# Causal masks of attention on VectorE alone, with a new order of calls on four engines

## The diff under test

The third matmul of the diagonal score tiles goes; VectorE adds that mask to the tile in PSUM (`acausal`), and ScalarE's exponentials of those tiles wait for VectorE. In the maxima, the addition of the mask and the reduction become one operation, `tensor_tensor_reduce`, whose second operand is the mask behind up to three blocks of zeros; it scales the sum by -1, takes the minimum, writes the sum back to PSUM and the minimum into the table of maxima. ScalarE loads the table of the gelu function before `feats(t, 0)`, where it loaded it within that call, and `exp_table(t)` stands first in each step. The lists of calls of TensorE, ScalarE and VectorE are reordered.

```diff
-        cm = sb(ctx, [P, 2, P])
+        masks = sb(ctx, [P, 5, P])
+        cm = masks[:, 3:5, :]
+        cmx = masks[:, 0:4, :].rearrange("p a d -> p (a d)")
...
             # TensorE, scores(t, k)
-                m = e.matmul(b[:, 0:n], K2[r][:, jb * P:(jb + 1) * P], Q2[r][:, i0:i0 + n], start=False, stop=not diag)
-                if diag:
-                    m = e.matmul(b[:, 0:P], identB[:], cmB[:, 1, :], start=False, stop=True)
-                m.then_inc(p_sc.up((t, k)), 1)
+                e.matmul(b[:, 0:n], K2[r][:, jb * P:(jb + 1) * P], Q2[r][:, i0:i0 + n], start=False,
+                         stop=True).then_inc(p_sc.up((t, k)), 1)
...
             # ScalarE, scores(t, k)
-                q.wait_ge(*p_sc[t, k])
                 q.wait_ge(*(d_el[t, k - NS] if k >= NS else d_el[t - 1, k + NTL - NS]))
                 q.wait_ge(*p_hop[t - 1, k])
+                q.wait_ge(*(d_sm if jb >= 4 * c else p_sc)[t, k])
...
             # ScalarE, step t
+                exp_table(t)
                 if t == NH:
                     xT(0, 0)
                     xT(1, 1)
-                exp_table(t)
                 scores(t, 0)
...
                 scores(t, 11)
+                hopend(t - 1, 1)
+                gelu_table(t)
+                feats(t, 0)
                 proj(t + 2, 0, 2)
-                hopend(t - 1, 1)
-                feats(t, 0)
-                gelu_table(t)
                 share(t, 0)
+                av(t, 1)
                 proj(t + 2, 1, 3)
-                av(t, 1)
+                mrow(t + 1)
+                hopend(t, 0)
                 gelu2(t - 1)
...
             # VectorE, maxima and masks
-            def causal(t, k):
-                s = bank(k % 2)[:, o:o + P]
-                e.tensor_tensor(s, s, cm[:, 0, :], ALU.add).then_inc(d_cm.up((t, k)), 1)
...
             def smax(t, k):
-                e.tensor_reduce(n[:, c, ib:ib + 1], bank(k % 2)[:, 0:hi - lo], AX.X, ALU.max, negate=True).then_inc(d_max.up((t, k)), 1)
+                s = bank(k % 2)[:, 0:hi - lo]
+                if c == ib // 4:
+                    q.wait_ge(ld["cm"], 16)
+                    q.wait_ge(*d_zero["cm"])
+                    e.tensor_tensor_reduce(s, s, cmx[:, 4 * P - (hi - lo):4 * P], -1.0, FAR, ALU.add, ALU.min,
+                                           accum_out=n[:, c, ib:ib + 1]).then_inc(d_max.up((t, k)), 1)
+                else:
+                    e.tensor_reduce(n[:, c, ib:ib + 1], s, AX.X, ALU.max, negate=True).then_inc(d_max.up((t, k)), 1)
...
+            def acausal(t, k):
+                if t >= NH:
+                    return
+                q.wait_ge(ld["cm"], 16)
+                q.wait_ge(*p_sc[t, k])
+                s = bank(2 + k % 2)[:, 0:P]
+                e.tensor_tensor(s, s, cm[:, 1, :], ALU.add).then_inc(d_sm.up((t, k)), 1)
...
             # VectorE, first half of step t
+                acausal(t, 0)
+                acausal(t, 1)
                 scores(t, 0)
+                acausal(t, 2)
                 smax(t + 1, 0)
                 scores(t, 1)
-                scores(t, 2)
-                scores(t, 3)
-                causal(t + 1, 1)
-                causal(t + 1, 2)
+                acausal(t, 3)
                 smax(t + 1, 1)
+                scores(t, 2)
+                scores(t, 3)
                 smax(t + 1, 2)
+                scores(t, 4)
                 tail(t - 2, 0)
-                share(t - 1, 1)
-                causal(t + 1, 3)
                 smax(t + 1, 3)
-                scores(t, 4)
+                scores(t, 5)
                 smax(t + 1, 4)
                 tail(t - 2, 1)
+                share(t - 1, 1)
                 smax(t + 1, 5)
```

More of the change, by code:

```diff
@@ L24 @@
 BIG = float(2.0 ** 100)
+FAR = 3.0e38
 NH = NB * HA
@@ L147, in program @@
         gb = sb1([P, 2, DH])
-        cmB = sb1([P, 2, P], BF16)
         ini = sb1([P, 2, 66])
@@ L248, in program @@
         maxes = [(t, k) for t in heads for k in (range(NTL) if t == 0 else (0, 1, 2, 3, 4, 5, 6, 7, 8, 9, 11, 10))]
-        maskings = [(t, k) for t, k in maxes if UNITS[k][1] == UNITS[k][0] // 4]
         hops = [(t, k) for t in heads for k in (0, 2, 1, 3, 4, 5, 7, 9, 6, 8, 10, 11)]
@@ L290, in program @@
         a_oft = signal("a_oft", halves)
-        d_zero = signal("d_zero", ["w0d", "WG", "ini", "lw"])
-        d_ident = signal("d_ident", ["R", "B", "cm"])
+        d_zero = signal("d_zero", ["w0d", "WG", "cm", "ini", "lw"])
+        d_ident = signal("d_ident", ["R", "B"])
         d_turn = signal("d_turn", range(4))
@@ L297, in program @@
         d_max = signal("d_max", maxes)
-        d_cm = signal("d_cm", maskings)
+        d_sm = signal("d_sm", [(t, k) for t, k in by_tile if tiles[k][1] >= 4 * tiles[k][0]])
         d_nm = signal("d_nm", heads)
@@ L427, in sync @@
             e.dma_start(WV2[:, :, 0:DH], I["L0_attn_Wv"].rearrange("f (h d) -> f h d", h=HA)).then_inc(ld["wv2"], 16)
-            e.dma_start(cm[:], I["c_causal"].rearrange("a p d -> p a d")).then_inc(ld["cm"], 16)
+            e.dma_start(cm, I["c_causal"].rearrange("a p d -> p a d")).then_inc(ld["cm"], 16)
             for t in range(2):
@@ L680, in scores @@
                 b = bank(2 + k % 2)
-                diag = jb >= 4 * c
                 e.matmul(b[:, 0:n], K1[r][:, jb * P:(jb + 1) * P], Q1[r][:, i0:i0 + n], start=True, stop=False)
-                m = e.matmul(b[:, 0:n], K2[r][:, jb * P:(jb + 1) * P], Q2[r][:, i0:i0 + n], start=False, stop=not diag)
-                if diag:
-                    m = e.matmul(b[:, 0:P], identB[:], cmB[:, 1, :], start=False, stop=True)
-                m.then_inc(p_sc.up((t, k)), 1)
+                e.matmul(b[:, 0:n], K2[r][:, jb * P:(jb + 1) * P], Q2[r][:, i0:i0 + n], start=False,
+                         stop=True).then_inc(p_sc.up((t, k)), 1)
             def av(t, k):
@@ L824, in tensor @@
                     turn(t - 4, 6)
+                scores(t, 1)
                 graph2(t - 1, 9)
                 graph2(t - 1, 6)
-                scores(t, 1)
                 graph2(t - 1, 8)
+                scores(t, 2)
                 smax(t + 1, 0)
-                graph2(t - 1, 10)
                 smax(t + 1, 1)
-                scores(t, 2)
+                av(t, 0)
                 tailT(t - 2, 0)
@@ L837, in tensor @@
                 tailT(t - 2, 1)
-                av(t, 0)
                 smax(t + 1, 2)
@@ L848, in tensor @@
                 scores(t, 5)
-                tail(t - 2, 1)
+                av(t, 1)
+                av(t, 2)
+                scores(t, 6)
+                graph2(t - 1, 10)
                 smax(t + 1, 4)
@@ L852, in tensor @@
                     linear(3, 6)
-                scores(t, 6)
+                tail(t - 2, 1)
+                scores(t, 7)
                 smax(t + 1, 5)
                 projv(t + 1, 0)
-                graph2(t - 1, 11)
[L857 to L864, removed]
+                scores(t, 8)
+                av(t, 3)
+                smax(t + 1, 6)
+                smax(t + 1, 7)
+                scores(t, 9)
+                projv(t + 1, 1)
+                smax(t + 1, 8)
+                smax(t + 1, 9)
+                av(t, 4)
+                graph2(t - 1, 11)
+                scores(t, 10)
                 av(t, 5)
@@ L868, in tensor @@
                     linear(5, 7)
[L869 to L872, removed]
+                scores(t, 11)
+                av(t, 6)
                 graph1(t, 0)
-                scores(t, 11)
                 proj(t + 2, 0, 2)
-                av(t, 6)
                 av(t, 9)
                 av(t, 7)
-                proj(t + 2, 1, 3)
+                av(t, 8)
                 graph2b(t - 1)
@@ L882, in tensor @@
                     qkv(0)
-                av(t, 8)
+                av(t, 10)
                 smax(t + 1, 11)
-                av(t, 10)
                 av(t, 11)
+                proj(t + 2, 1, 3)
+                smax(t + 1, 10)
+                graph1(t, 1)
                 graph2(t, 0)
-                smax(t + 1, 10)
                 graph2(t, 2)
-                graph1(t, 1)
                 graph2(t, 1)
@@ L1234, in scalar @@
                 scores(t, 2)
+                tailT(t - 2, 0)
                 scores(t, 3)
@@ L1237, in scalar @@
                     linear(1, 6)
-                tailT(t - 2, 0)
-                share(t - 1, 1)
-                if t == 0:
-                    linear(2, 7)
                 tailT(t - 2, 1)
@@ L1244, in scalar @@
                 if t == 0:
+                    linear(2, 7)
+                scores(t, 5)
+                share(t - 1, 1)
+                if t == 0:
                     linear(3, 6)
-                scores(t, 5)
                 scores(t, 6)
+                scores(t, 7)
                 projv(t + 1, 0)
+                scores(t, 8)
                 av(t, 0)
-                scores(t, 7)
                 projv(t + 1, 1)
-                scores(t, 8)
+                scores(t, 9)
```

(49 more changed lines are left out.)

## What the kernel has to compute

```python
sim = einsum('bhid,bhjd->bhij', q, k)            # per head 1024 x 1024
sim = where(triu(ones, k=1), -finfo.max, sim)
attn = softmax(sim)
out = einsum('bhij,bhjd->bhid', attn, v)
adj = clip(attn + eye, 0, 1); deg = sum(adj, -1)
feats = v
for l in range(2):
    h = feats @ gnn_w[l] + gnn_b[l]
    feats = gelu(adj @ h / deg + feats)
out = out + feats @ lin_w + lin_b
return layer_norm(out @ Wo)
```

## Where the time went without the edit

| | before |
|---|---|
| time of the profiled execution | 1531.81 us |
| span in the profile | 1530.0 us |
| TensorE, matmuls | 1415.9 us busy, 93% |
| VectorE | 1220.6 us busy, 80% |
| ScalarE | 1007.4 us busy, 66% |
| GpSimd | 365.9 us busy, 24% |
| mean granted TensorE clock | 0.97 |

### Profiler output for the unedited kernel

How to read it: one execution, slowest core, us unless ns; L and a number is a source line. 1 busy time by engine, 2 the same in 40 slices (tenths; PEclk the granted TensorE clock), 3 DMA queues, 4 the chain that set the end, 5 groups by cost and what they waited for, 6 DMA issues and landing times. The chain is left out here.

```text
span 1530.0 us, 29012 instructions
## 1 busy us (share of the span) xinstructions
PE 1415.9 (93%) x9944; PEld 1102.1 (72%) x9944; DVE 1220.6 (80%) x3495; ACT 1007.4 (66%) x2376; POOL 365.9 (24%) x474
## 2 busy tenths in 40 slices
PE   5999999999999999999999999999788999999895
PEld 3677787878887788778777788777456566666663
DVE  6478888878887878878888888885798888887875
ACT  2366666667677677666666666666455787778573
POOL 2022221221122111322222222222233322222211
PEclk8599999999999999999999999999898999999999
DMA  5012211121112111121111211220300000000100
GB/s 134 1 35 49 58 29 32 40 43 29 29 32 50 31 29 32 39 42 29 29 32 34 48 29 29 63 47 1 93 22 18 22 22 18 22 18 22 28 12 21
DMA packets 40668, 53.30 MB, mean 35 GB/s; under 512 B 11678, under 2 KB 23882, under 8 KB 40522
## 3 DMA queue, kind: packets, MB, share of 16 engines
q1 hardware_dynamic: 40522, 51.46, 15.2%
HBM read 9.89 MB, written 1.05 MB: 7 GB/s over the span
## 5 line engine op out<-in xcount | busy, mean ns | idle before, releaser
L1146 ACT ACTIVATE t<-PS 128x512 f32<-128x512 f32 (+3 forms) x384 | 189.0, 492 | 144.5 <-PE PS L685 94.9
L1651 DVE TENSOR_TENSOR t<-t 128x512 fp32r<-128x512 f32 (+3 forms) x384 | 209.7, 553 | 8.8 <-ACT t L1147 5.5
L1634 DVE TENSOR_REDUCE t<-PS 128x1 f32<-128x512 f32 (+3 forms) x384 | 203.7, 550 | 15.9 <-PE PS L656 11.3
L1147 ACT ACTIVATE t<-PS 128x512 fp32r<-128x512 f32 (+3 forms) x384 | 188.5, 491 | 0.0
L735 PE MATMUL PS<-t 128*128 128x512 f32 (+3 forms) x384 | 147.6, 384 | 21.8 <-ACT t L1180 21.6
L656 PE MATMUL PS<-t 128*128 128x512 f32 (+3 forms) x384 | 145.1, 379 | 16.6 <-DMA t<-t 8.0
L1303 ACT ACTIVATE t<-PS,t 128x128 f32<-128x128 f32 x256 | 113.2, 464 | 67.9 <-DVE t L1913 67.9
L1443 POOL TENSOR_TENSOR t<-t 128x256 f32<-128x256 f32 x64 | 39.3, 614 | 482.7 <-DVE t L1671 482.7
L1479 POOL TENSOR_TENSOR t<-t 128x16 f32<-128x16 f32 x32 | 92.8, 2900 | 233.9 <-DVE t L1752 233.9
L682 PE MATMUL PS<-t 128*128 128x512 f32 (+3 forms) x384 | 146.5, 381 | 2.2 <-DMA t<-t 2.2
L683 PE MATMUL PS<-t 65*128 65x512 f32 (+3 forms) x384 | 135.7, 353 | 0.0
(11 more groups left out here) (204 smaller groups left out, 3827.9 us busy)
## 6 DMA issues: line engine op xcount, KB each, us to landing
t<-t SPq DMA_DIRECT2D x184, 128.0 KB, 2.3
t<-t SPq DMA_DIRECT2D x62, 256.0 KB, 3.4
t<-in_c_rot SPq DMA_DIRECT2D x4, 512.0 KB, 5.2
t<-in_L_ffn_wqkv SPq DMA_DIRECT2D x2, 768.0 KB, 6.7
t<-in_L_attn_Wv SPq DMA_DIRECT2D x2, 512.0 KB, 7.4
out<-t SPq DMA_DIRECT2D x4, 256.0 KB, 2.3
t<-in_L_ffn_w SPq DMA_DIRECT2D x2, 341.0 KB
t<-in_L_attn_x SPq DMA_DIRECT2D x2, 256.0 KB, 2.9
```

The costliest lines, as they stand in the source:

```text
L1146: e.activation(Es[:, k % NS, 0:n], b[:, 0:n], ACT.Exp).then_inc(a_es.up((t, k)), 1)
L1147: e.activation(Eh[:, o:o + n], b[:, 0:n], ACT.Exp).then_inc(a_eh.up((t, k)), 1)
L1634: e.tensor_reduce(n[:, c, ib:ib + 1], bank(k % 2)[:, 0:hi - lo], AX.X, ALU.max, negate=True).then_inc(d_max.up((t, k)), 1)
L1651: e.tensor_tensor(El[:, o:o + n], Es[:, k % NS, 0:n], f32(Eh[:, o:o + n]), ALU.subtract).then_inc(d_el.up((t, k)), 1)
```

## Measured

Run time went down by 1.1%.

The changed kernel takes 1512.55 us, the median of four runs (1505.44 to 1515.4), against 1528.64 us before: a ratio of 0.9887, 95% interval [0.9867, 0.9908]. It is faster by 16 us, where 40 us were forecast. The ratios given here are not the quotients of the medians; they differ from them by up to 0.0012.

What follows compares the result with a forecast made beforehand. The prediction took TensorE to set the pace in the head stage. Of the 59.9 us of mask matmuls taken off it, two thirds, 40 us, were counted on, giving 1488 us, with a range from 1466 to 1525 us.

Steps and rivals of the forecast that it cites:

- 40 us were forecast: Whole kernel: two thirds of the mask matmuls' 59.9 us was counted on as gain, 40 us.
- the direction: Whole kernel: faster by over 0.3% had a chance of 0.78, within 0.3% 0.09, slower 0.13.
- a cost on VectorE, 0.66 us a head: Diagonal maxima on VectorE: one fused operation at the reduction's 685 ns plus an 82 ns accumulator read, 0.66 us a head.
- the price of a mask matmul: Heads on TensorE: removing 256 mask matmuls of 234 ns wins at most 60 us, 1.87 of 30.9 us a head.
- a term put at nothing: VectorE in the heads: 256 mask additions of 293 ns leave the maxima, as many come for the scores, and they cancel.
- 25.9 us in a head: VectorE after the change: 25.9 us in a head of 28 to 30 us, about nine tenths.
- Part of the gain returned, as forecast: Diagonal score tiles: with two score banks, part of the gain was expected to return as waits for VectorE.
- 290.25 busy us of 300: Head stage, 400 to 700 us: TensorE, busy 290.25 of 300 us at full granted clock, was taken to set the pace.

## Looking back

### Why the forecast had the direction right and the size wrong

**The main cause.** The gain of 16 us is what the fused maxima bring by themselves, the mask addition and the reduction of a diagonal unit in one operation of VectorE. Put alone into the kernel before, with nothing else changed, they took it from 1527.18 to 1513.36 us, 13.8 us. The clock does not explain it: in executions with a mean granted clock of 0.975 or 0.976 the kernel before took 1526.03 and 1530.46 us, and with the fused maxima 1512.6 to 1515.9 us. In the profiled executions 12.8 us lie between the loads of exponential's table in steps 1 and 31, one head each (944.82 to 931.98 us), at a granted clock of 1.00 in both. The new order of calls (of TensorE, ScalarE and VectorE; GpSimd's is unchanged) and the earlier table load, without the fused maxima and with the score masks still on TensorE, came to 1524.31 us, a ratio of 0.9987 [0.9961, 1.0013] to the kernel before: nothing measurable. And the move of the score masks, for which the forecast counted on 40 us, came out at 1.7 us (1514.22 with the masks on TensorE, 1512.55 on VectorE), less than either scatters.

So the direction was right by luck. The time of 1512.55 us lies inside the range that was given, 1466 to 1525 us, but the gain comes from a part of the change, the fused maxima, of which the forecast counted only a cost on VectorE, 0.66 us a head.

**The step that failed: the price of a mask matmul.** The forecast took 256 matmuls at the 234 ns of their row, 59.9 us, as time on the engine that sets the end. The trace of before shows the next matmul starting 0.049 us behind a mask matmul's start, on average of 229; the rest of the 234 ns overlaps with its neighbours. Leaving the mask matmuls out of the kernel before gave 1516.01 against 1529.88 us: 13.9 us, 54 ns each. (The two figures agree partly by chance: the matmul behind a mask loses time too, and part of it all is made up later. A second mask matmul behind each added only 5.7 us, 22 ns each.) So the term was over four times too big, and the 40 us counted on were nearly three times what the matmuls can give.

**The other step that failed: a term put at nothing.** The forecast put the fused maximum at the reduction's duration, 685 ns, plus a read of the accumulator of 82 ns. Measured: 691 and 140 ns at 512 columns. It put VectorE at 25.9 us in a head; it has 26.1 (257.91 of 300 us, in a step of 30.39). Its price was about right, its worth was not: the additions that left the maxima and those that came to the scores were set against each other and both left out, so that fusing seemed to bring only the cost of the read. Each counts by itself. Fusing saves an addition of 293 ns and adds a read of 140 ns, eight times a head, 1.2 us, and that is worth 13.8 us. The additions on the score tiles are eight of 296 ns or 2.4 us a head, and without them, the scores left unmasked, the changed kernel takes 1498.02 us, 14.5 us less. With these prices the sum is 13.8 for the fusing, 13.9 to 16.2 for the matmuls (in the old and the new order), less 14.5 for the additions: 13 to 16 us, against 16 measured. In the new order the fusing was worth 10.1 us (1524.31 to 1514.22), and with that and the 16.2 the sum is 12.

**Part of the gain returned, as forecast, but not by the waits that the trace names.** A step is here the distance from one load of exponential's table to the next, one head's worth of time; in steps 18 to 29 VectorE has layer norms besides the heads, in the plain steps 9 to 17 it has not. Medians are given. This is what waited longest on ScalarE from 100 to 1000 us after (engine, line, released by; us in total, times, longest):

```profile
engine line waited for: us in total, times, longest us
ACT t L1144 <- DVE PS L1639: 61.8, 120, 1.2
ACT t L1123 <- PE PS L666: 53.8, 29, 1.9
```

The exponentials waited 61.8 us for the mask additions (L1639). Yet the plain steps take 30.40 us with the additions and 30.42 without them: there these waits cost nothing. In the steps with layer norms it is 31.33 against 31.04. TensorE from 100 to 1000 us after shows next to no wait for VectorE:

```profile
engine line waited for: us in total, times, longest us
PE PS L733 <- ACT t L1178: 19.6, 29, 0.7
PE PS L657 <- DVE t L1627: 6.7, 16, 0.7
PE PS L657 <- DMA t<-t: 2.8, 6, 0.6
```

But between the loads of exponential's table in steps 1 and 31, at a granted clock of 1.00 in both, the same 5981 matmuls were busy 910.42 us before and 905.42 us with the fused maxima alone, where only VectorE had less to do. Some of TensorE's busy time was waiting, so its 290.25 busy us of 300 did not mean that TensorE alone set the pace. The fused maxima alone made the layer-norm steps 0.79 us shorter (31.72 to 30.93) and the plain ones not (30.98, 30.94); leaving out the mask matmuls made both about 0.3 to 0.4 us shorter. So the steps with layer norms are held by VectorE as well, the plain ones by TensorE.

**What stays open.** The changed kernel and the same without the score additions differ by 14.5 us in their medians and by 17.3 us in the two profiled executions (spans of 1513.6 and 1496.3 us). Of the 17.3, 5.7 us lie between the table loads of steps 1 and 31 (925.21 against 919.5 us), 3.6 behind the last of them and 8 ahead of the first (85.61 against 77.66 us). Ahead of the first TensorE's granted clock differs, as these stretches show, first in the changed kernel, then in the one without the additions (busy time of TensorE, instructions, granted clock):

```profile
core 0: us, PE busy (x), PEclk, DMA share, GB/s
46.00:56.00 10.00, 10.00 (x20) 0.50 0.00 0
56.00:66.00 10.00, 10.00 (x40) 0.50 0.00 0
66.00:76.00 10.00, 9.39 (x56) 0.89 0.01 2
```

```profile
core 0: us, PE busy (x), PEclk, DMA share, GB/s
46.00:56.00 10.00, 10.00 (x31) 0.64 0.00 0
56.00:66.00 10.00, 10.00 (x71) 1.00 0.00 1
66.00:76.00 10.00, 9.40 (x58) 1.00 0.25 54
```

TensorE stays at 1.2 GHz (0.50) into the third stretch with the additions, and is at 2.4 GHz from the second without them, though it is busy throughout in both. With the masks on TensorE in the new order, step 1's load also comes early, at 77.88 us. There the two loads are 930.48 us apart: the move of the masks won 5.3 us between them and lost 7.7 us ahead of the first, one execution of each. Whether the additions delay the rise in every execution was not tried, and so the 14.5 us are not fully told apart into VectorE's time and the clock. The clock's mean is not all of it: at 0.975 one execution with the additions took 1513.29 us, and one without them 1498.61.

The stretch behind step 31's load (496.5 us before, 502.8 after) was not taken apart by a run. The move of the score masks was not run in the old order of calls. And whether the fused maxima act through VectorE's time alone, or also because the banks of the maxima come free sooner, is not shown: TensorE's named waits for the reductions, 4.4 us from 100 to 1000 us before, are gone with them, far less than 13.8 us.

### What to carry to other kernels

Price a matmul by the starts around it in the trace, its own distance to the next (here 49 ns) and what the matmul behind it loses, not by its row's mean (234 ns); a run with it left out gave 54 ns. A busy share near 100% on TensorE does not show that TensorE alone sets the pace; compare steps that differ in one engine's load (here those with and without layer norms) before a second engine's time is left out of the sum. When one operation comes to an engine and another goes, price each by itself, and test the parts of a bundled change apart: here a side part, the fused maxima, carried the gain, and the part that gave the change its name returned nearly all that it won.

### What the runs showed of the hardware

A wide fp32r matmul holds the next up longer behind a narrow matmul than behind a wide one. In the trace of before it is 0.202 us behind a bf16 mask matmul of 128 columns against 0.119 elsewhere at 256 columns (L682), and 0.315 against 0.232 at 512 (L610; means over 28 or 29 matmuls). The change of type is not needed for it: at 512 columns L735 takes 0.335 us behind the fp32r matmuls of 128 columns of L740 and 0.284 behind those of L702, against 0.235 behind 512 columns of L736. What makes it, no run here shows. Where a bf16 matmul of 128 columns stands twice, the first holds the next up by 0.068 us and the second by 0.035 (228 pairs); alone it is 0.049. The fused add-and-minimum runs at the pace of a plain reduction from PSUM (691 against 684 ns at 512 columns), and its accumulator read takes 140 ns, where that of the product with an accumulator takes 81.
